# Graph messages and a mixture of experts: the down product one period on, Newton ahead of the gate's steps, selects two blocks ahead, dense steps from unit 5

**Trace summary.** How to read it: one execution, slowest core, us unless ns; L and a number is a source line. 1 busy time by engine, 2 the same in 40 slices (tenths; PEclk the granted TensorE clock), 3 DMA queues, 4 the chain that set the end, 5 groups by cost and what they waited for, 6 DMA issues and landing times.

```text
span 425.5 us, 7709 instructions
## 1 busy us (share of the span) xinstructions
PE 365.8 (86%) x2714; PEld 237.6 (56%) x2714; DVE 326.2 (77%) x863; ACT 259.6 (61%) x613; POOL 256.0 (60%) x311
## 2 busy tenths in 40 slices
PE   4869988899999999987577799888889888889885
PEld 3536644455565667654335566555667555666552
DVE  5887764866776997966669888888888888888782
ACT  5756827223212849697786867668667767766540
POOL 5824437777777778777778777776555566610000
PEclk9969989899999999999887999999999999999999
DMA  7801117778777765689765677676666665730001
GB/s 239 299 2 43 58 56 225 217 251 252 230 231 239 220 176 164 198 238 353 214 201 158 201 232 225 202 226 185 183 183 192 201 182 169 206 114 26 27 26 50
DMA packets 32455, 75.43 MB, mean 177 GB/s; under 512 B 10888, under 2 KB 10888, under 8 KB 32416
## 3 DMA queue, kind: packets, MB, share of 16 engines
q0 software_dynamic: 17920, 58.73, 47.5%
q1 hardware_dynamic: 14496, 16.20, 11.0%
HBM read 66.53 MB, written 8.39 MB: 176 GB/s over the span
## 4 chain that ended last, share of the span: by engine, by line
PE 56%; DVE 19%; ACT 17%; issue 4%; DMA 2%; SPq 1%; ACTq 0%; DVEq 0%
PE bank L1025 20%; PE bank L1139 20%; ACT ratio_rows L547 10%; PE bank L1096 9%; DVE rows L845 5%; DVE acc L967 2%; PE bank L1195 2%; DVE sharedT L985 2%; DMA acc<-in_x_dram 2%; PE bank L1155 2%; PE bank L1059 1%; PE bank L1223 1%; ACT shareT L618 1%; ACT junk L492 1%; ACT wg_in L645 1%
## 5 line engine op out<-in xcount | busy, mean ns | idle before, releaser
L457 POOL DMA_INDIRECT rows<-h_dram,at_i x224 | 229.3, 1024 | 91.4 <-issue 65.0
L1139 PE MATMUL bank<-rows,wsel 128*128 128x512 f16 x448 | 122.1, 392 | 8.4 <-DVE rows L845 4.3
L1139 PEld LDWEIGHTS bank<-rows,wsel 128*128 128x128 f16 x448 | 59.7, 137 | 46.5 <-issue 9.8
L547 ACT ACTIVATE ratio_rows<-rows,ratio 128x512 f16<-128x512 f16 x128 | 81.4, 710 | 0.0
L1025 PE MATMUL bank<-w2s,sharedT 128*128 128x512 f16 x192 | 44.2, 380 | 25.0 <-DVE sharedT L985 24.0
L1025 PE MATMUL bank<-wgT,xnT 128*128 128x512 f16 x192 | 48.0, 404 | 1.7 <-DVE xnT L750 1.7
L845 DVE TENSOR_TENSOR rows<-rows,ratio_rows 128x2048 f16<-128x2048 f16 x32 | 39.6, 1239 | 11.0 <-ACT ratio_rows L547 11.0
L1025 PE MATMUL bank<-xnT,w1s 128*128 128x128 f16 x768 | 47.1, 223 | 0.0
L1096 PE MATMUL bank<-sort_tiles 128*128 128x192 f16 (+1 forms) x256 | 45.1, 341 | 1.1 <-DVE sort_tiles L781 1.1
L1025 PEld LDWEIGHTS bank<-xnT,w1s 128*128 128x128 f16 x768 | 44.6, 100 | 0.0
L1025 PEld LDWEIGHTS bank<-w2s,sharedT 128*128 128x128 f16 x192 | 17.5, 98 | 46.8 <-DVE sharedT L985 26.5
(11 more groups left out here) (171 smaller groups left out, 565.1 us busy)
## 6 DMA issues: line engine op xcount, KB each, us to landing
out_dram<-result SPq DMA_DIRECT2D x16, 256.0 KB
rows<-h_dram,at_i POOLq DMA_INDIRECT x224, 3.8
acc<-in_x_dram SPq DMA_DIRECT2D x3, 1024.0 KB, 10.6
h_dram<-result SPq DMA_DIRECT2D x8, 256.0 KB, 4.3
h_dram<-sharedT SPq DMA_DIRECT2D x7, 256.0 KB, 3.8
acc<-in_x_dram SPq DMA_DIRECT2D x2, 512.0 KB, 4.0
wg_in<-in_L_gnn_weight_dram SPq DMA_DIRECT2D x1, 1024.0 KB, 8.6
sort_tiles<-in_L_ffn_W_dram SPq DMA_DIRECT2D x4, 256.0 KB, 6.3
```

What stands on the lines that cost most here:

```text
L457: g.indirect_dma_start(row_tile(n, t), None, h_dram[0:EARLY * P if c == ONE else N, :], bass.IndirectOffsetOnAxis(ap=at_i[c][:, b, t:t + 1 ...
L547: last = nc.scalar.activation(ratio_rows[:, k % 2, t, :], row_tile(n, sub * TI + t)[:, 0:D], ACT.Copy, scale=ratio[c][:, b, sub * TI + t:s ...
L1139: last = nc.tensor.matmul(out_ap, left, right, start=(first and t == 0 and i == 0), stop=(t == m - 1 and i == len(terms) - 1))
```

**Starting point.**

| what | value |
|---|---|
| median time (3 runs, 424.16 to 431.74) | 426.51 us |
| the profiled execution: its own time, its span | 427.24 us, 425.5 us |
| busy: PE, DVE, ACT, POOL | 365.8, 326.2, 259.6, 256.0 us |
| granted TensorE clock, mean | 0.968 |
| stretch 280 to 300 us: PE, DVE, ACT, POOL busy of 20 | 16.80, 17.39, 14.16, 12.64 us |
| stretch 200 to 225 us: PE, DVE busy of 25; granted clock | 17.89, 17.50 us; 0.81 |
| chain that ended last: PE, DVE, ACT | 56%, 19%, 17% |

**Reference program.**

```
x = x + gnn(layernorm(x), weight, src, dst, edge_weight)
x = x + ffn(layernorm(x), Wg, bg, W1, b1, W2, b2)

gnn:  h = x @ weight.T                    # x: 2048 x 512, weight: 512 x 512
      out[src[e]] += edge_weight[e] * h[dst[e]]      # 32768 edges, segment sum
ffn:  logits = x @ Wg + bg                # 8 experts, the best 2 of a row
      share = softmax over the best 2
      hidden = gelu(x @ W1[e] + b1[e])    # 512 x 64 for each expert
      out = sum over e of share[e] * (hidden @ W2[e] + b2[e])
```

**Change tried.** On TensorE the down product of block p - 3 now stands in period p behind the first half of the messages (before: block p - 2 at the period's end). On VectorE the low half of the shared product and the Newton steps of the layer norm stand ahead of the gate's steps, `xnT`'s low half ahead of `finish`, the sums ahead of the first fold, and the select of block n + 2 is the last work of the period (before: that of n + 1 at its start). ScalarE's tanh stands behind the layer norm's output. Newton's halving is folded into the operation on the variance. The dense steps begin at unit 5, the weights' splits move ahead, the last `hot_low` is made by the loop over units (its condition holds there now), and the first three TWO blocks are gathered tile by tile as ONE's slots come free.

```diff
@@ -75,11 +75,12 @@
 EPS = 1e-5
 MAGIC = float(0x5F3759DF)
 OUT = -4096.0
+HALF_MAGIC = MAGIC - float((1 << 30) + (1 << 22))
 
 
 NODES0 = EARLY + 3
 STATISTICS = ((6, 7), (8,), (9, 10), (11,), (12, 13), (14,), (15,)) + ((),) * 9
-HOT_FROM = 6
+HOT_FROM = 5
 HOT_BUFS = 4
 
 
@@ -337,7 +338,7 @@
             c, b, _ = unit(n)
             if c == ONE:
                 return b - RING[ONE] + 1
-            return (14, 15, 16)[b] if b < RING[TWO] else NB + b - RING[TWO] + 1
+            return NB + b - RING[TWO] + 1
 
         def row_tile(n, t):
 
@@ -452,8 +453,11 @@
             def gather(n):
 
                 c, b, r = unit(n)
-                wait(g, sums_done, slots_free(n))
+                if c == ONE or b >= RING[c]:
+                    wait(g, sums_done, slots_free(n))
                 for t in range(GT[c]):
+                    if c == TWO and b < RING[c]:
+                        g.wait_ge(sums_done, NB - RING[ONE] + (r * GT[c] + t) // GT[ONE] + 1)
                     g.indirect_dma_start(row_tile(n, t), None, h_dram[0:EARLY * P if c == ONE else N, :],
                                          bass.IndirectOffsetOnAxis(ap=at_i[c][:, b, t:t + 1], axis=0))\
                      .then_inc(gathered[c][r][t // TI], 16)
@@ -598,13 +602,14 @@
                 for s in steps_in(u - 1):
                     if s % GT[HOT] == GT[HOT] - 1:
                         hot_high(s // GT[HOT])
-                if u == NB - 1:
+                if u == NB - 2:
                     split_hi(s_small, 96, gws[:, 0, :, :], gw_in[:, :, :])
                     split_hi(s_small, 96, b2s[:, :], b2_in[:, :])
+            split_hi(s_w1, 16 * KD, w1s[:, 0, :, :], w1_in)
             a.wait_ge(ratio_made, 1)
             for sub in range(2):
                 times_ratio(NB, sub)
-            split_hi(s_w1, 16 * KD, w1s[:, 0, :, :], w1_in)
+            split_hi(s_w2, 16, w2s[:, 0, :, :], w2_in)
 
             for p in range(NB + 3):
                 b, d, h, bh = p - 1, p - 2, p % 2, 1 - p % 2
@@ -628,18 +633,15 @@
                     a.wait_ge(mean_known, p + 1)
                     nc.scalar.activation(xn[:, h, :], acc[:, p, :], ACT.Square, bias=neg_mean[:, h:h + 1],
                                          accum_out=squares[:, h:h + 1]).then_inc(squares2_made, 1)
-                if 1 <= p < NB + 1:
-                    a.wait_ge(top_known, b + 1)
-                    nc.scalar.activation(tanh_half[:, bh, :], lead[:, bh, :], ACT.Tanh, scale=0.5).then_inc(tanh_done, 1)
                 if p < NB - 1:
                     times_ratio(n + 1, 1)
                 if p < NB:
                     a.wait_ge(shift_known, p + 1)
                     nc.scalar.activation(xn[:, h, :], acc[:, p, :], ACT.Identity, bias=shift[:, h:h + 1],
                                          scale=rstd[:, h:h + 1]).then_inc(y_made, 1)
-                if p == 0:
-                    split_hi(s_w2, 16, w2s[:, 0, :, :], w2_in)
                 if 1 <= p < NB + 1:
+                    a.wait_ge(top_known, b + 1)
+                    nc.scalar.activation(tanh_half[:, bh, :], lead[:, bh, :], ACT.Tanh, scale=0.5).then_inc(tanh_done, 1)
                     a.wait_ge(up_done, b + 1)
                     for k in range(KF):
                         last = nc.scalar.activation(hidden[:, bh, k * P:(k + 1) * P], bank[UP][:, k * P:(k + 1) * P],
@@ -652,8 +654,7 @@
 
             def rsqrt_newton(y, xv, t):
 
-                nc.vector.tensor_scalar(y.bitcast(I32), xv.bitcast(I32), -0.5, MAGIC, ALU.mult, ALU.add)
-                own(nc.vector.tensor_scalar(xv, xv, -0.5, None, ALU.mult))
+                own(nc.vector.tensor_scalar(y.bitcast(I32), xv.bitcast(I32), -0.5, HALF_MAGIC, ALU.mult, ALU.add))
                 for _ in range(3):
                     own(nc.vector.scalar_tensor_tensor(t, y, y, xv, ALU.mult, ALU.mult))
                     own(nc.vector.scalar_tensor_tensor(y, t, 1.5, y, ALU.add, ALU.mult))
@@ -890,16 +891,16 @@
                 select(u + 1)
                 for k in batches_in(u + 1):
                     places(k)
+                if u == NB - 1:
+                    low = slice(32, 32 + NE)
+                    split_low(1, gws[:, 1, :, :], gw_in[:, :, :], gws[:, 0, :, :])
+                    split_low(2, b2s[low, :], b2_in[low, :], b2s[low, :])
+                    split_low(3, w1s[:, 1, :, :], w1_in, w1s[:, 0, :, :])
                 add_messages(u)
                 for i in nodes_in(u):
                     node(i)
                 if LAST[TWO] in batches_in(u - 2):
                     make_ratio(TWO)
-                if u == NB - 1:
-                    low = slice(32, 32 + NE)
-                    split_low(1, gws[:, 1, :, :], gw_in[:, :, :], gws[:, 0, :, :])
-                    split_low(2, b2s[low, :], b2_in[low, :], b2s[low, :])
-            hot_low(NB // TI - 1)
             v.wait_ge(sums_read, NB)
             all_stored(v)
 
@@ -931,6 +932,7 @@
                 v.wait_ge(sp_read, T * NB + 1)
             for sub in range(2):
                 fold(NB, sub)
+            select(NB + 1)
 
             def finish(p, bh):
 
@@ -943,24 +945,20 @@
             for p in range(NB + 3):
                 b, d, h, bh = p - 1, p - 2, p % 2, 1 - p % 2
                 n = p + NB
-                if 3 <= p and p != NB + 1:
-                    finish(p, bh)
-                if p < NB - 1:
-                    select(n + 1)
                 if 1 <= p < NB + 1:
 
                     v.wait_ge(yT_hi, b + 1)
                     nc.vector.scalar_tensor_tensor(xnT[:, bh, 1, :, :].rearrange("p k n -> p (k n)"), bank[XT2][:, :],
                                                    SC_X, xnT[:, bh, 0, :, :].rearrange("p k n -> p (k n)"),
                                                    ALU.mult, ALU.subtract).then_inc(yT_split, 1)
+                if 3 <= p and p != NB + 1:
+                    finish(p, bh)
                 if 2 <= p < NB + 2:
 
                     v.wait_ge(hidden_made, d + 1)
                     v.wait_ge(spread_done, d + 1)
                     nc.vector.tensor_tensor(shared[:, h, :], hidden[:, h, :], bank[SHARE][:, :], ALU.mult)\
                       .then_inc(shared_made, 1)
-                if p < NB - 1:
-                    fold(n + 1, 0)
                 if p < NB:
 
                     v.wait_ge(sums_done, n + 1)
@@ -970,6 +968,22 @@
                     v.wait_ge(sums_read, n + 1)
                     nc.vector.tensor_scalar(neg_mean[:, h:h + 1], sums[:, h:h + 1], -1.0 / D, None, ALU.mult)\
                       .then_inc(mean_known, 1)
+                if p < NB - 1:
+                    fold(n + 1, 0)
+                if 2 <= p < NB + 2:
+                    v.wait_ge(shared_hi, d + 1)
+                    nc.vector.tensor_tensor(sharedT[:, h, 1, :, :].rearrange("p k n -> p (k n)"), shared[:, h, :],
+                                            sharedT[:, h, 0, :, :].rearrange("p k n -> p (k n)"), ALU.subtract)\
+                      .then_inc(shared_split, 1)
+                if p == NB + 1:
+                    finish(p, bh)
+                if p < NB:
+
+                    v.wait_ge(squares2_made, p + 1)
+                    own(nc.vector.tensor_scalar(var[:, h:h + 1], squares[:, h:h + 1], -0.5 / D, -0.5 * EPS, ALU.mult, ALU.add))
+                    rsqrt_newton(rstd[:, h:h + 1], var[:, h:h + 1], newton[:, h:h + 1])
+                    nc.vector.tensor_tensor(shift[:, h:h + 1], neg_mean[:, h:h + 1], rstd[:, h:h + 1], ALU.mult)\
+                      .then_inc(shift_known, 1)
                 if 1 <= p < NB + 1:
 
                     v.wait_ge(gate_done, b + 1)
@@ -980,20 +994,8 @@
                       .then_inc(top_known, 1)
                     own(nc.vector.max_index(top_at[:, bh, :], top[:, bh, :], logits[:, bh, :]))
                     nc.vector.tensor_copy(top_f[:, bh, :], top_at[:, bh, 0:2])
-                if 2 <= p < NB + 2:
-                    v.wait_ge(shared_hi, d + 1)
-                    nc.vector.tensor_tensor(sharedT[:, h, 1, :, :].rearrange("p k n -> p (k n)"), shared[:, h, :],
-                                            sharedT[:, h, 0, :, :].rearrange("p k n -> p (k n)"), ALU.subtract)\
-                      .then_inc(shared_split, 1)
-                if p == NB + 1:
-                    finish(p, bh)
-                if p < NB:
-
-                    v.wait_ge(squares2_made, p + 1)
-                    own(nc.vector.tensor_scalar(var[:, h:h + 1], squares[:, h:h + 1], 1.0 / D, EPS, ALU.mult, ALU.add))
-                    rsqrt_newton(rstd[:, h:h + 1], var[:, h:h + 1], newton[:, h:h + 1])
-                    nc.vector.tensor_tensor(shift[:, h:h + 1], neg_mean[:, h:h + 1], rstd[:, h:h + 1], ALU.mult)\
-                      .then_inc(shift_known, 1)
+                if p < NB - 1:
+                    fold(n + 1, 1)
                 if 1 <= p < NB + 1:
 
                     v.wait_ge(tanh_done, b + 1)
@@ -1010,10 +1012,9 @@
```

(30 more changed lines are left out.)

**Predicted.** The prediction took a loop through TensorE and VectorE, with TensorE waiting 1.84 us a period for the down product's operand, as the bound; 426.5 - 17 - 1 - 4 + 4 = 408 us after rounding, range 400 to 416.

**After the run.** Run time went down by 4.3%.

The kernel with the change takes 407.03 us (median of 4 runs, 405.09 to 408.49), the kernel before beside it 425.84 us: ratio 0.957, 95% interval 0.951 to 0.963, faster. The ratio goes by executions in the fast state alone, without the one of 431.74 us before the change. Predicted were 408 us, 400 to 416.

A forecast was written before the change was run, and what follows sets the result against it.

The forecast's parts named there:

- the next limit is VectorE: Settled periods: once TensorE's wait goes, VectorE limits, with about 11.3 us of its own work a period, 0.1 less after folding.
- The way to the other side: Unit 6's late start carries on at a lower clock (10 us), ScalarE's fixed order holds the period at 12.6: about 432 us.
- the period falls to 11.2 us: Some 12 settled periods: from 12.63 to 11.2 us each, close to both engines' work, 12 x 1.4 = 17 us less.
- selects two blocks ahead take VectorE's work off the way to the transposes: VectorE's order in the periods: selects two blocks ahead clear the way to the transposes but shorten nothing by themselves; no size.
- 4 us off at the change of stages, about 1 us in the first period: Units to periods: earlier dense steps, w1's split moved and some slow clock save 4 us; the first settled period about 1.
- unit 5 costs 4 us: Dense steps from unit 5: TensorE starts about 4.6 us late at unit 6, later units give some back; 4 us charged.
- GpSimd's gathers still fit: Settled periods: GpSimd's gathers, about 10 us a block, still fit in the shorter period.
- the end gains nothing: Behind the last sums: the same chain remains, so no time is gained there.

**Why the prediction was right in its sum, and where its steps were off.**

The prediction put a wait of TensorE in each period at the centre, let the moved down product end it, took VectorE as the next limit, and added a gain at the change of stages and a cost at unit 5. The time came out as forecast, 407.03 us for 408 (its terms add up to 408.5). The mechanism at the centre was right; four terms and steps around it were not, and two errors of size nearly cancelled, which was luck.

The main cause of the gain: before the change TensorE came to the down product of a block 1.84 us before VectorE had made its last operand, in a loop of 12.63 us in which neither engine was full (TensorE busy 129.6 and VectorE 126.1 of 151.4 us). With the product one period later the operand is there 1.8 us before it is needed, and the period is 10.91 us; over 12 settled periods that is 20.5 us. With the down product alone moved, and the rest of the kernel as before, the period was 10.95 us and the kernel took 403.9 us, ratio 0.948 (0.944 to 0.952).

- Step "the next limit is VectorE": right. With four matmuls (0.86 us) taken out of each down product the period stayed at 10.89 us (409.0 us, one run), and TensorE's wait for VectorE's shares grew to about 1 us a period. The way to the other side, that ScalarE's fixed order holds the period at 12.6 us, did not show.
- Term "the period falls to 11.2 us": mis-sized. It is 10.91, and the 12 periods gave 20.5 us where 17 were forecast. The prediction took VectorE's own work as 12.63 less two of its waits, 1.3 us. A third, for ScalarE's copy of the transposes, was left out. Over the ten most regular periods before the change the three waits are 0.77, 0.46 and 0.29 us a period; less these and the 0.07 us of the operation that Newton's folded halving saves, the period would be 11.04 us. That is nearer, but still 0.13 above the measured 10.91, and this rest stays open. (Over 15 periods, the unsettled first ones among them, the third wait is 5.9 us, 0.39 each, and the same sum gives 10.90: that it meets the measured value is no proof.)
- Step "selects two blocks ahead take VectorE's work off the way to the transposes": wrong as a reading of the code. The select was the work just ahead of the transposes' low half before and is still, with the period's border between them; it is the same block's select at the same place of the cycle, and only `finish` (0.68 us) left that place. What VectorE's order did change is what stands between the shared product and its low half. With the whole change but the down product back at the period's end, the period was 11.20 us and the kernel took 411.4 us: this order, with two small changes that came with it (the folded halving, ScalarE's tanh), is worth 1.43 us a period without the move, which the prediction did not price. 0.81 us of it are the gate's steps behind the low half (put ahead again: 12.01 us), and 0.54 us the first fold behind the sums, where it does not wait for ScalarE (put ahead again: 11.74 us). On top of the moved product it brings almost nothing, 10.95 to 10.91: with the product alone moved VectorE's waits are down to 0.14 us a period already.
- Term "4 us off at the change of stages, about 1 us in the first period": the size was near, 4.1 us in all, but the place was wrong (the stages are the units, batches of messages, and then the periods). The wait for the first fold, which the 4 us were taken from, grew from 4.29 to 5.53 us: the split of w1 (2.29 us) now stands on VectorE ahead of that fold. The gain came in the next two periods. Period 1, where that split had stood, fell from 16.79 to 12.83 us, and the granted clock in it rose from 0.80 to 1.00. With the down product alone moved and the splits in their old places period 1 was still 16.65 us at 0.80; with all of the change but the moved product it was 12.84 us at 1.00. So this fall comes from the rest of the change, the new order or the moves at the change of stages, and not from the moved product. Over the first three periods that rest is worth about half of the 4.1 us, for with the product alone moved 2.1 us were gained as well.
- Term "unit 5 costs 4 us": the wait was right (4.6 expected, 4.08 measured), the giving back was not. From unit 5 to period 0 the kernel lost 6.0 us, the wait and a granted clock of 0.59 in the 4 us behind it; 0.7 us came back after that. With the dense steps from unit 6 again and all else of the change kept, the kernel took 403.1 us, ratio 0.944 against 0.957.
- Step "GpSimd's gathers still fit": right in the main. Over ten settled periods ScalarE waited for a gather once, 0.6 us; in two other kernels (dense steps from unit 6 again; four matmuls fewer in each down product) one such wait of about 2 us made a single period about 12 us long.
- Step "the end gains nothing": right; from the transposes of the last block to the end it was 16.9 us before and 17.6 us after.

So too small a gain in the periods (17 for 20.5) and too small a cost at unit 5 (4 for 6.0) nearly cancelled, and the forecast time was met more closely than its terms deserve. By the medians the whole change is slower than its best part: the down product moved alone gave 403.9 us, the whole without the dense steps' move 403.1 us, which the intervals (0.944 to 0.952 and 0.941 to 0.947) hardly tell apart. The parts that were moved at the change of stages (the splits of the weights, the gathers tile by tile) were not tried alone; what each is worth there stays open.

**What to carry to other kernels.**

In a loop over several in-order engines, a wait of 1.8 us can be taken away from either side, by a later consumer or by an earlier producer, and the two do not add: the gain is cut off by the busiest engine's own work. Work that bound out by subtracting all of that engine's waits in the settled stretch, the small ones too; here that bound was 0.13 us above the measured period. Write an engine's order as a cycle before pricing a move: one across the border between two iterations may be no move at all. And a wait placed early in an in-order queue, here for data that comes a unit later, holds back everything behind it (VectorE stood 9.49 us, TensorE 4.08); starting work sooner pays only if its input is there.

**What the runs showed of the hardware.**

With the dense steps, which VectorE begins and TensorE sums, started one unit earlier, TensorE waited 4.08 us for the selects of unit 6. The wait cost more than its length, for the granted clock fell behind it. Stretches of the changed kernel (from and to in us, length; PE, PEld, DVE, ACT, POOL busy with their instructions; granted clock, DMA share, GB/s):

```profile
136.07:140.20 4.13, 4.13 (x12) 1.67 (x13) 4.13 (x8) 2.35 (x8) 0.00 (x0) 0.59 0.21 76
140.20:145.00 4.80, 4.80 (x38) 3.36 (x37) 4.77 (x12) 4.18 (x14) 2.27 (x3) 1.00 0.49 166
```

After 4.1 us of idling, matmuls of 512 columns started 0.43 us apart, at the 1.2 GHz level, and later 0.22 us apart at 2.4 GHz. The Trainium skill, "TensorE: Matmul & The Clock Gate", section "Wait — 56ns, not 53.3ns?", gives 426.7 and 215.7 ns from start to start for N = 512 at the two levels; the trace agrees.

Single gathers took about twice their usual 0.95 us while VectorE ran a long operation. In the changed kernel (start, duration, instruction, idle before):

```profile
209.25 2.01 POOL L461 DMA_INDIRECT rows<-h_dram,at_i  x1 [0.30 <-issue]
211.57 0.95 POOL L461 DMA_INDIRECT rows<-h_dram,at_i  x1 [0.30 <-issue]
```

The first ran beside the split of w1 on VectorE (208.16 to 210.45). In the kernel before the change that split stood in the next period, and there too a long gather lay beside it, while the gathers around 209 us took 0.94 and 0.95 us:

```profile
221.99 2.29 DVE L873 SCALAR_TENSOR_TENSOR w1s<-sort_tiles,w1s 128x2048 f16<-128x2048 f32 x1
...
223.19 1.90 POOL L457 DMA_INDIRECT rows<-h_dram,at_i  x1 [0.30 <-issue]
```

The Trainium skill, "SBUF — State Buffer", section "SBUF: two separate sides", says that VectorE and GpSimd share a pair of ports, and that an operation of VectorE with two inputs from SBUF and one of GpSimd that reads SBUF exclude each other on it, for the whole of the one that starts first. The split has two such inputs, and the gather takes its row numbers (`at_i`) from SBUF. The lengths of 2.01 and 1.90 us are in keeping with that; that the port is the cause was not tried by a run of its own.
